# Rope attention: scores computed as queries by keys directly, with mask and low half added on VectorE

**Trace summary.** One profiled execution on the slowest core, in us unless ns is written; L12 is line 12 of the kernel. 1 busy time (PEld: TensorE's weight loads), 2 busy tenths in 40 slices (PEclk: granted clock), 3 DMA queues, 4 the chain that ended last, 5 costly groups with the idle time before them and its releaser, 6 DMA issues.

```text
span 1744.5 us, 27366 instructions
## 1 busy us (share of the span) xinstructions
PE 1718.9 (99%) x8680; PEld 1418.0 (81%) x8680; DVE 1214.9 (70%) x2250; ACT 860.9 (49%) x2435; POOL 971.7 (56%) x808
## 2 busy tenths in 40 slices
PE   7999999999999999999999999999999999999999
PEld 6888888776878888888888888888888888888887
DVE  7566666888876666666666678766666666666686
ACT  7656665735444454444444453444444444444451
POOL 3223231467575665756566573666574666657562
PEclk9999999999999999999999999999999999999999
DMA  6101010031010111102011011011110111101001
GB/s 214 29 15 37 13 35 7 22 104 49 25 49 13 54 31 36 42 18 54 25 42 40 26 47 31 25 55 37 30 42 18 54 30 36 42 18 48 25 25 49
DMA packets 37429, 69.45 MB, mean 40 GB/s; under 512 B 4427, under 2 KB 5195, under 8 KB 37235
## 3 DMA queue, kind: packets, MB, share of 16 engines
q1 hardware_dynamic: 37362, 68.61, 13.3%
HBM read 66.50 MB, written 2.10 MB: 39 GB/s over the span
## 4 chain that ended last, share of the span: by engine, by line
PE 93%; DVE 3%; POOL 1%; ACT 1%; issue 1%; DMA 0%; SPq 0%; POOLq 0%; DVEq 0%; ACTq 0%
PE ps L445 27%; PE ps L447 27%; PE ps L446 27%; PE ps L717 4%; PE ps L698 3%; PE ps L655 1%; PE ps L624 1%; PE ps L971 1%; DVE negmax L1603 1%; PE ps L972 0%; POOL rope_a L3461 0%; DVE ot_lo L1636 0%; DVE ot_lo L1631 0%; ACT probs L2680 0%; POOL probs L3479 0%
## 5 line engine op out<-in xcount | busy, mean ns | idle before, releaser
L3479 POOL TENSOR_TENSOR probs<-probs,rsums 128x512 f32<-128x512 f32 (+1 forms) x160 | 194.5, 1216 | 278.0 <-DVE rsums L1621 277.9
L3461 POOL TENSOR_TENSOR rope_a<-rope_a,rope_b 128x512 f32<-128x512 f32 x160 | 206.6, 1291 | 146.3 <-DVE rope_b L1596 146.0
L445 PE MATMUL ps<-wo_hiL,ot_hi 128*128 128x512 f32 x608 | 245.0, 403 | 3.7 <-DVE ot_lo L1636 2.6
L445 PE MATMUL ps<-xt_hi,wq_hiL 128*128 128x512 f32 x608 | 243.4, 400 | 0.4 <-DVE xt_lo L1531 0.2
L447 PE MATMUL ps<-wo_hiL,ot_lo 128*128 128x512 f32 x608 | 237.9, 391 | 0.0
L447 PE MATMUL ps<-xt_hi,wq_loL 128*128 128x512 f32 x608 | 237.8, 391 | 0.0
L446 PE MATMUL ps<-wo_loL,ot_hi 128*128 128x512 f32 x608 | 237.3, 390 | 0.0
L446 PE MATMUL ps<-xt_lo,wq_hiL 128*128 128x512 f32 x608 | 236.9, 390 | 0.0
L2680 ACT ACTIVATE probs<-ps,negmax 128x128 f32<-128x128 f32 x512 | 181.5, 372 | 90.7 <-DVE negmax L1603 90.7
L2697 ACT CAST ot_hi<-ps 128x512 fp32r<-128x512 f32 (+1 forms) x160 | 90.6, 567 | 253.6 <-PE ps L447 253.5
L3473 POOL TENSOR_TENSOR q_loL<-rope_a,q_hiL 128x512 fp32r<-128x512 f32 x128 | 164.3, 1293 | 25.2 <-ACT q_hiL L2667 25.2
(11 more groups left out here) (233 smaller groups left out, 4206.3 us busy)
## 6 DMA issues: line engine op xcount, KB each, us to landing
raw<-in_L_proj SPq DMA_DIRECT2D x108, 256.0 KB, 2.7
raw<-in_L_out SPq DMA_DIRECT2D x76, 256.0 KB, 2.7
raw<-in_F_w SPq DMA_DIRECT2D x16, 256.0 KB, 2.8
ct_raw<-in_ctx_t SPq DMA_DIRECT2D x8, 256.0 KB, 5.9
x<-in_x SPq DMA_DIRECT2D x8, 256.0 KB, 6.2
cn_raw<-in_ctx SPq DMA_DIRECT2D x8, 256.0 KB, 7.1
out<-x SPq DMA_DIRECT2D x8, 256.0 KB, 2.1
raw<-in_L_kv SPq DMA_DIRECT2D x6, 256.0 KB, 2.8
```

The costliest lines, as they stand in the source:

```text
L445: pe.matmul(dst, l_hi, r_hi, start=start, stop=False)
L3461: gp.tensor_tensor(rope_a[:, a], rope_a[:, a], rope_b[:], ALU.add).then_inc(L.s_rsum, 1)
L3479: gp.tensor_tensor(pv, pv, rsums[:, b % 2].unsqueeze(2).to_broadcast([P, GH, L.keys]), ALU.mult).then_inc(L.s_p, 1)
```

**Timings so far.**

- time, median of 3 runs: 1749.39 us (1747.48 to 1749.43)
- the profiled execution: 1746.31 us, span 1744.5 us
- TensorE matmul busy: 1718.9 us, 99%
- TensorE weight load busy: 1418.0 us, 81%
- VectorE busy: 1214.9 us, 70%
- ScalarE busy: 860.9 us, 49%
- GpSimd busy: 971.7 us, 56%
- share of TensorE in the chain that ended last: 93%
- granted TensorE clock: 9 tenths or more in every slice

**Task.**

```python
queries = (q @ Wq.T).reshape(B, Sq, NHEADS, HEAD_DIM).transpose(0, 2, 1, 3)
keys = (k @ Wk.T).reshape(B, Skv, KVHEADS, HEAD_DIM).transpose(0, 2, 1, 3)
values = (v @ Wv.T).reshape(B, Skv, KVHEADS, HEAD_DIM).transpose(0, 2, 1, 3)
queries = _rope(queries)
keys = _rope(keys)
...
scores = jnp.einsum('bhqd,bhkd->bhqk', queries, keys) * scale
causal = jnp.tril(jnp.ones((Sq, Skv), dtype=bool))
scores = jnp.where(causal[None, None], scores, jnp.finfo(scores.dtype).min)
attn = jax.nn.softmax(scores, axis=-1)
ctx = jnp.einsum('bhqk,bhkd->bhqd', attn, values)
ctx = ctx.transpose(0, 2, 1, 3).reshape(B, Sq, NHEADS * HEAD_DIM)
return ctx @ Wd.T
```

**Change tried.** In the rope layers the scores are made with queries on the partitions. For each of four heads one matmul has the high queries as weights and 256 moving columns, the high keys and beside them the low keys (`k_two` holds both), and a second has the low queries as weights and the 128 high keys, added onto the first 128 columns. A head's two column blocks are two partial sums; four heads fill PSUM banks 2 and 3. VectorE adds the mask to the first block into `probs`, and adds the second block onto that in a second pass. Row maximum and exponentials read `probs` in SBUF instead of PSUM. The four transposes, the tile `st` and the use of bank 5 go. The waits follow: `masked` waits until the half of `probs` is free. The hand-made orders of all engines are changed in the rope layers and in the stretches between the layers; that of TensorE in `group` is shown.

```diff
-            L.k_hi = at(f"k_hi{n}", [P, B, s, P], F32R, r_k)
-            L.k_lo = at(f"k_lo{n}", [P, B, s, P], F32R, r_k + kv)
+            L.k_two = at(f"k_two{n}", [P, 2, B, s, P], F32R, r_k)
+            L.k_hi, L.k_lo = L.k_two[:, 0], L.k_two[:, 1]
...
 
                     if b or ahead:
                         pe.wait_ge(L.s_st, B * i + B * ahead + b)
+                    else:
+                        pe.wait_ge(ln_done, LNT[phase] + B)
                     if b % HALF == 0:
                         pe.wait_ge(L.s_qk, L.ready("KQ", i, b // HALF) + ahead * L.kinds_group("KQ"))
                     tok = slice(b * P, (b + 1) * P)
-                    out = ps[:, ST_BANK, :].rearrange("p (h t) -> p h t", h=GH)
-                    triple(pe, out, L.k_hi[:, b, 0], L.k_lo[:, b, 0], L.q_hi[:, :, tok], L.q_lo[:, :, tok],
-                           True, True).then_inc(L.s_kq, 1)
+                    for h in range(GH):
+                        both = ps[:, S_BANK + h // 2, h % 2 * 2 * P:(h % 2 + 1) * 2 * P].rearrange("p (s k) -> p s k", s=2)
+                        pe.matmul(both, L.q_hi[:, h, tok], L.k_two[:, :, b, 0], start=True, stop=False)
+                        mm = pe.matmul(both[:, 0], L.q_lo[:, h, tok], L.k_hi[:, b, 0], start=False, stop=True)
+                    mm.then_inc(L.s_kq, 1)
 
                 def scores(b, i):
                     bank = S_BANK + (b % 2 if L.sources == 1 else 0)
                     pe.wait_ge(L.s_e, B * i + b + 1)
-                    if L.rope:
-                        pe.wait_ge(L.s_st, B * i + b + 1)
-                        for h in range(GH):
-                            mm = pe.transpose(ps[:, bank, h * P:(h + 1) * P], st[:, h * P:(h + 1) * P], ident)
-                        mm.then_inc(L.s_s, 1)
-                        return
                     if b % HALF == 0:
                         pe.wait_ge(L.s_qk, L.ready("KQ", i, b // HALF))
                     for h in range(GH):
...
                     out_proj(7, 2)
 
                 def group(i):
-                    scores(0, i)
+                    fillers(0, i, only=0)
                     keys_queries(1, i)
-                    fillers(0, i, only=0)
-                    scores(1, i)
+                    fillers(0, i, only=1)
                     keys_queries(2, i)
                     transposes(0, i)
-                    fillers(0, i, only=1)
+                    fillers(1, i, only=0)
+                    fillers(1, i, only=1)
                     heads_out(0, i)
-                    scores(2, i)
-                    fillers(1, i, only=0)
-                    keys_queries(3, i)
-                    fillers(1, i, only=1)
                     fillers(2, i, only=0)
                     transposes(1, i)
+                    keys_queries(3, i)
                     out_proj(0, i)
                     heads_out(1, i)
+                    fillers(3, i, only=0)
                     transposes(2, i)
-                    fillers(3, i, only=0)
-                    scores(3, i)
                     out_proj(1, i)
+                    heads_out(2, i)
+                    fillers(3, i, only=1)
                     keys_queries(4, i)
-                    fillers(3, i, only=1)
-                    heads_out(2, i)
-                    scores(4, i)
                     transposes(3, i)
+                    out_proj(2, i)
+                    keys_queries(5, i)
+                    heads_out(3, i)
                     fillers(4, i, only=0)
-                    keys_queries(5, i)
+                    out_proj(3, i)
+                    transposes(4, i)
+                    keys_queries(6, i)
                     fillers(4, i, only=1)
-                    transposes(4, i)
-                    heads_out(3, i)
-                    out_proj(2, i)
-                    scores(5, i)
-                    keys_queries(6, i)
+                    heads_out(4, i)
+                    keys_queries(7, i)
                     fillers(5, i, only=0)
-                    heads_out(4, i)
-                    out_proj(3, i)
-                    keys_queries(7, i)
-                    scores(6, i)
-                    fillers(5, i, only=1)
                     transposes(5, i)
-                    scores(7, i)
                     out_proj(4, i)
                     heads_out(5, i)
                     transposes(6, i)
+                    fillers(5, i, only=1)
+                    out_proj(5, i)
+                    transposes(7, i)
+                    heads_out(6, i)
                     fillers(6, i, only=0)
-                    out_proj(5, i)
-                    heads_out(6, i)
-                    fillers(7, i, only=0)
-                    transposes(7, i)
                     out_proj(6, i)
                     heads_out(7, i)
+                    fillers(7, i, only=0)
+                    out_proj(7, i)
                     keys_queries(0, i, 1)
                     fillers(7, i, only=1)
-                    out_proj(7, i)
 
                 def begin(b, k):
                     fillers(b, 0, PROLOGUE, only=k)
...
                     v.tensor_tensor(view(rope_b[hp:P]), view(ps[0:hp, bank, :]), sin[hp:P],
                                     ALU.mult).then_inc(L.s_rope, 1)
 
+                def masked_scores(b):
+                    return probs[:, b % 2 * GH * P:(b % 2 + 1) * GH * P].rearrange("p (h k) -> p h k", h=GH)
+
                 def row_max(b, i):
+                    if L.rope:
+                        v.wait_ge(L.s_st, B * i + b + 1)
+                        v.tensor_reduce(negmax[:, b % 2], masked_scores(b), X_AXIS, ALU.max,
+                                        negate=True).then_inc(L.s_smax, 1)
+                        return
                     bank = S_BANK + (b % 2 if L.sources == 1 else 0)
                     v.wait_ge(L.s_s, B * i + b + 1)
                     sc = ps[:, bank:bank + L.sources, :].rearrange("p n (g k) -> p (n g) k", k=L.keys)
                     v.tensor_reduce(negmax[:, b % 2], sc, X_AXIS, ALU.max, negate=True).then_inc(L.s_smax, 1)
-                    if L.rope:
-                        return
                     v.wait_ge(L.s_smax, B * i + b + 1)
                     v.tensor_scalar(nbias[:, b % 2], negmax[:, b % 2], L.scale, None, ALU.mult).then_inc(L.s_nb, 1)
 
                 def masked(b, i, ahead=0):
 
                     v.wait_ge(L.s_kq, B * i + B * ahead + b + 1)
-                    if b or ahead:
-                        v.wait_ge(L.s_s, B * i + B * ahead + b)
+                    if b >= 2:
+                        v.wait_ge(L.s_t, B * i + b - 1)
+                    elif ahead:
+                        v.wait_ge(L.s_t, B * i + B - 1)
                     m = mask2[:, b:b + 1, :] if L.name == "L2" else mask3[:, 0:1, :]
-                    v.tensor_tensor(st[:].rearrange("p (h t) -> p h t", h=GH),
-                                    ps[:, ST_BANK, :].rearrange("p (h t) -> p h t", h=GH),
-                                    m.to_broadcast([P, GH, P]), ALU.add).then_inc(L.s_st, 1)
+                    both = ps[:, S_BANK:S_BANK + 2, :].rearrange("p n (h s k) -> p (n h) s k", h=2, s=2)
+                    half = masked_scores(b)
+                    v.tensor_tensor(half, both[:, :, 0], m.to_broadcast([P, GH, P]), ALU.add).then_inc(L.s_mk, 1)
+                    v.wait_ge(L.s_mk, B * i + B * ahead + b + 1)
+                    v.tensor_tensor(half, half, both[:, :, 1], ALU.add).then_inc(L.s_st, 1)
 
                 def row_sum(b, i):
                     v.wait_ge(L.s_e, B * i + b + 1 + (2 // L.sources))
...
                     act.wait_ge(L.s_smax if L.rope else L.s_nb, B * i + b + 1)
                     if L.packed and (b or i):
                         act.wait_ge(L.s_t, B * i + b)
-                    if L.rope and b >= 2:
-                        act.wait_ge(L.s_t, B * i + b - 1)
                     offset = negmax if L.rope else nbias
                     for h in range(GH):
                         at_ = h * L.keys
                         row = at_ + (b % 2 * GH * P if L.rope else 0)
-                        e = act.activation(probs[:, row:row + L.keys],
-                                           ps[:, bank + at_ // 512, at_ % 512:at_ % 512 + L.keys], ACT.Exp,
+                        src = (probs[:, row:row + L.keys] if L.rope else
+                               ps[:, bank + at_ // 512, at_ % 512:at_ % 512 + L.keys])
+                        e = act.activation(probs[:, row:row + L.keys], src, ACT.Exp,
                                            bias=offset[:, b % 2, h:h + 1], scale=L.scale,
                                            accum_out=sums[:, b % 2, h:h + 1])
                     e.then_inc(L.s_e, 1)
```

More of the change, by code:

```diff
@@ L362, in build @@
             L.s_v = sem(f"{L.name}_v")
-            L.s_s = sem(f"{L.name}_s")
+            L.s_s = None if L.rope else sem(f"{L.name}_s")
             L.s_kq = sem(f"{L.name}_kq") if L.rope else None
```

(241 more changed lines are left out.)

795 lines of the change are left out of this document (377 added, 418 removed).

**Predicted.** The prediction took TensorE to bound the rope layers. A saving of 26 us less 4 us for new waits gave 22 us, from 1749.4 to 1727 us, range 1717 to 1744, with 0.86 for faster.

**After the run.**

| | before | after |
|---|---|---|
| time, median | 1748.43 us | 1717.61 us |
| range of the runs | 1747.0 to 1749.43 | 1716.05 to 1720.42 |
| span of the profiled execution | 1744.5 us | 1718.5 us |

The account below looks back on a forecast made before the run.

Parts of the forecast that it names:

- The bound: Rope layers: TensorE busy 716.8 of 720 us, VectorE 498.3; a shorter TensorE stream shortens the run almost one for one.
- The price of a batch: Rope-layer scores: 1.14 us falls to near 0.94, saving near 0.20 us; times 128 gives 26 us, bounds 18 to 33.
- a similar pair in the feed-forward: Feed-forward matmuls of 276 and 138 columns, high and low weights; the next pair starts 0.25 us later.
- the short matmul is held by its weight load: New score pairs: the 128-column matmul steps about 0.12 us like the 256-column one, so a pair takes 0.22 to 0.24.
- The 4 us taken back for new waits: Rope layers: next scores wait for the second pass on shared banks, VectorE's queue is fuller; TensorE waits cost 4 us.
- The sum: Whole kernel: 26 us saved minus 4 us of new waits gives 22 us, so 1727 us.
- The way to the other side: Second pass delays low halves and residuals in VectorE's order; TensorE waits 0.35 us a batch, 1768 us; slower 0.08.

**Why the prediction was right.**

**The main cause.** The change made the kernel 30.8 us faster (1748.43 to 1717.61 us, ratio 0.9831) because TensorE, which bounds the rope layers, has less to do in each of 128 batches: the four transposes that turned the scores back and the score matmuls took 1.14 us before, and the new score matmuls take 0.93 us, 27 us less together. With four transposes a batch put back that nothing waited for, the kernel took 1766.2 us, 48.6 us more. So four transposes in such a stream are worth 48.6 us; the remaining 17.8 us are, by difference, what the rest of the change cost, above all the new score product with its eight matmuls and eight weight loads instead of three and three.

**The bound.** The prediction said that a shorter TensorE stream shortens the run almost one for one, since TensorE was busy 716.8 of 720 us. That held: it was busy 715.7 of the same 720 us after, and the transposes put back, 0.37 us a batch on TensorE, cost 0.38 us a batch of the kernel's time.

**The price of a batch.** The prediction took 0.94 us for the new score matmuls, from a similar pair in the feed-forward and from layer 0, and with it 26 us of saving. The timeline of one batch shows 0.93 us, which makes 27 us. The reason it gave, that the short matmul is held by its weight load, is borne out by splitting the 256 columns: twelve matmuls of 128 columns took 1.29 us instead of the 0.87 us of eight, and the kernel 1769.9 us, for the same columns. The loads of the new score matmuls start 0.11 to 0.12 us apart, while single matmuls start as little as 0.06 us after the one before. The Trainium skill, page "TensorE: Matmul & The Clock Gate", section "LDWEIGHTS (loading the stationary operand)", gives the load of a weight tile as its columns divided by 1.2 in nanoseconds, 107 ns for 128; the measured step of 110 ns agrees. The same page of the Trainium skill, section "Back-to-back issue gap", gives about 81 ns for a sustained matmul of 128 columns; in these fp32r matmuls it was 110 ns, and the measurement decides.

**The 4 us taken back for new waits.** This term had the wrong cause. The prediction expected that VectorE's second pass and the shared score banks make TensorE wait 4 us more. With the second pass left out the kernel took 1718.0 us, the same as with it, so its 87.9 us of VectorE work fit under TensorE; and no score matmul waited for that pass (in the old order two did, 3.0 us in all). Yet TensorE's idle time did rise, from 25.6 to 31.7 us in the profiled executions, 1.3 us of it before the first matmul. The largest new waits are one of 2.7 us in the last feed-forward, which every variant of the changed kernel had, and three score matmuls' waits for the low half of the queries, 2.3 us in all. Without the later start the idle time rose by 4.8 us. That this comes near 4 us is luck; what makes the wait in the feed-forward was not tested.

**The sum.** The forecast was 26 - 4 = 22 us from 1749.4 us. In the profiled executions TensorE's busy time fell by 32.1 us and its idle time rose by 6.1 us, 26.0 us in all: the shorter stream was priced too low and the waits a little too low. Only about 27 of the 32 us are in the score stretch as the timeline of one batch prices it; the other 5 are not accounted for. The medians lie 30.8 us apart, 4.8 us more, of which the profile shows 1.2 us as a stretch of TensorE at 1.2 instead of 2.4 GHz in the execution profiled after, and 1.3 us as its later start. The rest is not explained.

**The way to the other side.** The prediction named VectorE's fixed order as the danger: TensorE waiting behind low halves and residuals, 0.35 us a batch, 1768 us. Such waits are real, and the new order avoids them. The new operations in the old order took 1779.1 us, slower than the kernel before, and TensorE waited there once a group for a low half (11.0 us in all), for a residual (10.0 us) and for the divided probabilities (9.0 us). But the reason is only in part the second pass, which the prediction blamed: without it the old order still took 1765.8 us, with the waits for low halves down to 0.7 us and the other two where they were. The mask pass writes into the tile of the probabilities and so waits for the transposes two batches earlier, 31.9 us in 28 waits of VectorE, at the head of its queue. That this wait makes the rest late is argued from its place and its count; it was not taken away by itself. Which engine's old order does the harm stays open: the engines' orders only fit each other as a set (TensorE's old one beside the new ones of the others would leave them waiting for each other), so that was not tried.

**Slack is not free without end.** With one more VectorE pass a batch the kernel took 1737.9 us, 20.3 us for 88 us of work, where the pass before it had cost nothing measurable. TensorE's busy time rose by 12.8 us for the same matmuls: the product of probabilities and values started 0.47 us after the matmul before it, where 0.23 is usual, and the profile named no wait. Whether VectorE's load or the longer path to each batch's row maximum is charged was not separated.

**What to carry to other kernels.**

Where TensorE is full, price a matmul by the step from its start to the next and count weight loads beside columns: two operands that meet the same weights should stream as one matmul, as one of 256 columns costs here little more than one of 128 (0.12 us from start to start in layer 0, against 0.11 us). When a tile takes over the part of another, each wait that comes with it holds up whatever the hand-made order has put behind it, so that order must be remade with the operations: the same operations took 1779.1 us in the old order and 1717.6 us in the new. Judge the two together, and don't infer from the old order that the operations are bad. Before moving work to an engine with room, ask of the trace how much room is left in that stage: here the first 88 us were free, with VectorE at 378 of 500 us, and the next cost 20, at 404 of 500. And beside TensorE's idle time look at its busy time for the same instructions, as short waits hide there.

**What the hardware showed that was not expected.**

A chain of fp32r matmuls of 128 columns, each with its own weights, runs at 0.11 us a matmul, and one of 256 columns paired with one of 128 at 0.23 us a pair; four transposes of 128 columns added to a full stream cost 0.38 us. VectorE took 687 ns for a pass of 512 elements with one operand in PSUM and the other and the result in SBUF, and 680 ns for a row maximum out of SBUF, against 685 ns for the mask pass of before. ScalarE's exponentials of 128 columns became a little slower with their source in SBUF instead of PSUM, 396 instead of 372 ns each; ScalarE is busy 51% of the span, and no TensorE wait grew that would point to it.
